# A Mamba block and a mixture of experts on eight cores: the same work in another order, with the gate's silu made from a tanh

## The chip, the cores and the metric

The kernel runs on all eight NeuronCores of one Trainium2 chip. Each core takes 128 of the 1024 rows; no core talks to another. The metric is the device time of the slowest core, in microseconds (us), median of several executions. Times of instructions come from one profiled execution, whose slowest core is core 7.

## The reference, cut to what matters

For each of four batches of 256 rows, width 256: a selective scan (Mamba) over the context, added to x with a gate; then a layer norm and a mixture of 32 experts, 8 of them chosen for each row.

```python
def xattn(ctx, z):                       # z is the layer norm of x
    x = ctx @ in_proj_w.T                # 256 channels
    x = silu(causal_conv(x, 4 taps) + conv_b)
    dt_low, B, C = split(x_proj_w @ x)   # 8, 16, 16
    dt = softplus(dt_proj_w @ dt_low + dt_proj_b)
    state = state * exp(dt * A) + (dt * x) * B     # 256 steps in time, 16 states
    y = sum over states of state * C
    return (y + D * x) * silu(z)

x = x + tanh(g_xattn) * xattn(ctx, layernorm(x))
h = layernorm(x)
w = softmax over the 8 largest of h @ gate_w.T, 0 for the others
g, u = h @ w_gate_proj[e].T, h @ w_up_proj[e].T     # 96 units per expert
x = x + tanh(g_ffn) * sum over e of (silu(g) * u * w[e]) @ w_down_proj[e].T
```

## The kernel before, in words

Every engine runs a list written out by hand, in order, and waits on semaphores; nothing reorders it. A core owns 128 times (`T`) of one batch. Channels lie on the partitions in two halves (`H = 2`). Five stages follow one another.

**Start.** SyncE loads all inputs on one queue, in the order of their use: the context and small weights (`first`), the identity, x for the norm (`xzs`), the later small weights, then 8 chunks of expert weights `wgu` (768 KB each) and `wd` in two parts. TensorE begins with `FILL_START` matmuls on zeros (`keep_awake`, L809), which compute nothing. It projects the context (L817), combines the two small projections to one matrix (`Wc`, L822), opens the two sums `pv` with the bias (L825), runs `FILL_CONV` more fillers and then waits for `u` (L832). ScalarE and VectorE make the convolution between them: the first tap on ScalarE (L413), three more on VectorE (L598), of which the second half gets one from ScalarE and GpSimd (L416, L317). VectorE takes the statistics of x ahead of the taps (L587). `u` is tanh and one VectorE operation (L423, L610).

**Softplus.** `dt` comes out of abs, exp, ln on ScalarE and four VectorE operations a half (L637, L620, L626, L633); GpSimd makes `du = dt * u` (L328).

**Scan.** States come in pairs, `STEPS = 8`. Pair 0 is scanned over all 256 times (L665); of the others only the core's own 128 are scanned (L688), from a start value that TensorE makes out of the history: `exponents(s)` (L899) sums the decay, ScalarE takes its exponential `ET` (`hist_decay`, L475), GpSimd multiplies by `duT` (`leave`, L353 and L361), and `states(s)` (L909) adds the products into the drive of the scan. VectorE does drive, scan and product of each pair (L676, L688, L697). `b_rows`, `c_rows` (L872) spread B and C over the partitions, `add_products` (L919) sums y. GpSimd also builds the diagonals that `exponents` needs (`diagonals`, L306).

**Norm and routing.** y times the gate of z (L724), plus x (L727), statistics, `rs2` by ln and exp on ScalarE (L539, L541), `xn` (L734), transposed on TensorE (L975), copied in halves of 16-bit (`xhi`, L544) and rest (`xlo`). `logits` is placed in the first gate product; the softmax weights `we` follow on VectorE (L747 to L762).

**Experts.** 8 chunks of 4 experts, 384 units. Each fp32 weight is split in a high part (`split_high`, ScalarE, L515, both of gate and up at once) and a low part, weight minus high (`split_low`). GpSimd makes the low part of all gate weights and of the first two chunks' up weights (L385); VectorE that of the later up weights (L768). The down weights are split in the same way, high on ScalarE (L526), low on GpSimd (L391), all 8 chunks. TensorE runs gate and up of a chunk together (`gate_up`, L998, L999, L1004), two chunks ahead of `hidden` (transposes, L1013) and `down` (L1024). ScalarE makes silu (L555), with a function table of its own; VectorE multiplies up, weight and silu in four pieces of 96 (`weighted`, L781) and takes the low part of the transposed product (L792). The low parts lie in tiles of the scan stage that are then free (`slot`, `wd_parts`), hence waits such as `S_ready` and `y_added` ahead of a split. The last operation is L798, then one DMA.

## Time and profile before

| what | us |
|---|---|
| median of 3 runs (lowest, highest) | 85.54 (85.37, 85.66) |
| profiled execution, span of the slowest core (7) | 83.5 |
| shortest span of a core | 80.0 |
| busy of core 7: PE, DVE, ACT, POOL | 72.8, 55.0, 51.5, 55.9 |

The median stands 2.04 us above the span of the profiled execution: the time also counts what lies around the first and last instruction. For the profiled execution itself only the span is given, so its own time is taken as that span and the same 2.04 us. "Busy" of PE holds all fillers. In the rows below an L number is a line of the kernel before; PE is TensorE, DVE is VectorE, ACT is ScalarE, POOL is GpSimd.

### The profile page before, as it was taken

How to read it: one execution, taken by the hardware profiler on the slowest of the kernel's cores; microseconds unless marked ns; L12 is line 12 of the kernel's file. 1: busy time of each engine (PE TensorE's matmuls, PEld its weight loads, DVE VectorE, ACT ScalarE, POOL GpSimd, SP SyncE). 2: the span in 40 equal slices, each digit the busy share in tenths (PEclk: the TensorE clock that was granted, in tenths of full speed). 3: DMA queues.
4: the chain of work that ended last, by engine and by line, in shares of the span. 5: the costliest groups of instructions: out<-in, count | busy, mean ns of one | idle time of the engine just before them, and what ended most of it. 6: DMA issues, size and time to landing. Idle time of an engine off the chain costs nothing.

```text
span 83.5 us, 1358 instructions; the slowest of 8 cores (80.0 to 83.5 us)
## 1 busy us (share of the span) xinstructions
PE 72.8 (87%) x433; PEld 51.4 (62%) x433; DVE 55.0 (66%) x119; ACT 51.5 (62%) x105; POOL 55.9 (67%) x61
## 2 busy tenths in 40 slices
PE   5799999998899977999497998979996988979970
PEld 2157437793789967998494336547764656566840
DVE  1017950089986898998976736499987866852640
ACT  3244650493999977559992123999893959544500
POOL 2053693045839999756599990008999999999910
PEclk9999999999999999999965579999999999999999
DMA  2899999999999989920000000000000000000001
GB/s 34 160 243 233 280 315 336 318 309 331 350 342 368 326 304 333 348 77 4 0 8 0 0 0 0 0 0 0 0 0 8 0 0 0 0 0 0 0 0 63
DMA packets 2438, 10.62 MB, mean 127 GB/s; under 512 B 376, under 2 KB 888, under 8 KB 2176
## 3 DMA queue, kind: packets, MB, share of 16 engines
q1 hardware_dynamic: 2416, 10.52, 40.0%
q10 hardware_dynamic: 16, 0.02, 0.3%
q8 instruction: 3, 0.05, 0.2%
q14 instruction: 3, 0.02, 0.1%
HBM read 10.41 MB, written 0.13 MB: 126 GB/s over the span
## 4 chain that ended last, share of the span: by engine, by line
PE 50%; POOL 22%; DVE 10%; ACT 6%; issue 5%; DMA 4%; DVEq 0%
PE ps L809 12%; DVE X L688 6%; POOL X L385 6%; POOL ET L385 6%; PE ps L899 5%; POOL dA L391 5%; DMA pk<-first 4%; PE ps L909 4%; POOL diagA L391 4%; PE ps L1024 4%; PE ps L919 3%; PE ps L832 3%; PE ps L817 3%; PE ps L822 2%; DVE X L697 2%
## 5 line engine op out<-in xcount | busy, mean ns | idle before, releaser
L809 PE MATMUL ps<-zeros 128*128 128x512 bf16 x37 | 14.4, 533 | 0.9 <-POOL zeros L295 0.9
L385 POOL TENSOR_TENSOR early<-wgu,early 128x768 f16<-128x768 f32 x6 | 9.7, 1642 | 7.8 <-ACT early L515 7.8
L306 POOL TENSOR_TENSOR diagA<-ident,Aneg 128x256 f32<-128x256 f32 x14 | 8.2, 615 | 3.9 <-DVE Aneg L583 3.9
L781 DVE SCALAR_TENSOR_TENSOR softplus<-ps,we,softplus 128x96 f32<-128x96 f32 x32 | 7.9, 307 | 2.6 <-PE ps L1004 1.5
L688 DVE TENSOR_TENSOR_SCAN X<-dA,ps 128x512 f32<-128x512 f32 x7 | 8.5, 1217 | 1.5 <-PE ps L909 1.4
L361 POOL TENSOR_TENSOR ET<-ET,duT 128x512 f32<-128x512 f32 x6 | 7.6, 1273 | 2.0 <-ACT ET L475 2.0
L809 PEld LDWEIGHTS ps<-zeros 128*128 128x128 bf16 x37 | 4.5, 128 | 7.2 <-issue 5.5
L481 ACT ACTIVATE dA<-dt,Aneg 128x127 f32<-128x127 f32 x28 | 8.9, 389 | 0.0
L909 PEld LDWEIGHTS ps<-Bh,ET 128*128 128x128 f32 x56 | 7.6, 199 | 0.3
L792 DVE TENSOR_TENSOR hT<-ps,hT 128x384 f16<-128x384 f32 x8 | 4.4, 553 | 4.4 <-ACT hT L561 4.4
L391 POOL TENSOR_TENSOR dA<-wd,dA 128x768 f16<-128x768 f32 x4 | 7.3, 1821 | 0.0
L899 PE MATMUL ps<-diagA,tail 128*128 128x256 f32 x28 | 7.3, 382 | 0.0
L909 PE MATMUL ps<-Bh,ET 128*128 128x1 f32 x56 | 7.0, 245 | 0.0
L919 PE MATMUL ps<-ident,X 128*128 128x128 f32 x32 | 5.9, 316 | 1.0 <-DVE X L697 1.0
L555 ACT ACTIVATE softplus<-ps 128x384 f32<-128x384 f32 x8 | 3.9, 491 | 4.6 <-PE ps L1004 4.6
L391 POOL TENSOR_TENSOR diagA<-wd,diagA 128x768 f16<-128x768 f32 x4 | 6.6, 1638 | 0.0
L475 ACT ACTIVATE ET<-ps 128x512 f32<-128x512 f32 x7 | 4.2, 594 | 3.2 <-PE ps L899 3.0
L515 ACT ACTIVATE early<-wgu 128x1536 f16<-128x1536 f32 x4 | 5.9, 1475 | 0.0
L676 DVE TENSOR_TENSOR ps<-du,ps 128x512 f32<-128x512 f32 x7 | 4.8, 692 | 1.1 <-DVE X L688 0.5
L998 PE MATMUL ps<-early,xhi 128*128 128x384 f16 x16 | 5.2, 326 | 0.3 <-ACT xhi L544 0.3
L999 PE MATMUL ps<-early,xhi 128*128 128x384 f16 x16 | 5.2, 326 | 0.0
L919 PEld LDWEIGHTS ps<-ident,X 128*128 128x128 f32 x32 | 4.1, 163 | 1.8 <-DVE X L697 1.8
(155 smaller groups left out, 172.1 us busy)
## 6 DMA issues: line engine op xcount, KB each, us to landing
wgu<-w_gu SPq DMA_DIRECT2D x8, 768.0 KB, 17.6
wd<-w_dn SPq DMA_DIRECT2D x2, 1536.0 KB, 20.0
pk<-first SPq DMA_DIRECT2D x1, 280.0 KB, 3.5
xzs<-xz SPq DMA_DIRECT2D x1, 256.0 KB, 5.1
pk<-later SPq DMA_DIRECT2D x1, 193.0 KB, 4.4
xrs<-xr SPq DMA_DIRECT2D x1, 128.0 KB, 15.1
out<-softplus SPq DMA_DIRECT2D x1, 128.0 KB, 1.7
ident<-eye SPq DMA_DIRECT2D x1, 64.0 KB, 3.3
```

Source lines behind the costliest of these rows:

```text
L306: nc.gpsimd.tensor_tensor(diagA[:, h, i:i + PAIR, :], ident[:, :].unsqueeze(1).to_broadcast([P, PAIR, P]), Aneg[:, h * NS + PAIR * s:h * N ...
L361: nc.gpsimd.tensor_tensor(ET[:, s - 1, :, :, :], ET[:, s - 1, :, :, :], duT[:, :].rearrange("p (h d) -> p h d", h=H).unsqueeze(2).to_broad ...
L385: nc.gpsimd.tensor_tensor(lo.rearrange("p k c -> p (k c)"), wgu[:, c, w, :, :].rearrange("p k c -> p (k c)"), hi.rearrange("p k c -> p (k ...
L391: nc.gpsimd.tensor_tensor(wd_parts(c)[:, 1, :, :], wd[:, c * CM:(c + 1) * CM, :], wd_parts(c)[:, 0, :, :], ALU.subtract).then_inc(low_down, 1)
L481: ins = nc.scalar.activation(dA[:, n - PAIR, h, 1:], dt[:, h, T + 1:], ACT.Exp, scale=Aneg[:, h * NS + n:h * NS + n + 1])
L515: nc.scalar.activation(slot(c)[:, 0, :, :, :].rearrange("p w k c -> p (w k c)"), wgu[:, c, :, :, :].rearrange("p w k c -> p (w k c)"), ACT ...
L688: nc.vector.tensor_tensor_scan(X[:, n, :, :].rearrange("p k h t -> p (k h t)"), dA[:, n, :, :].rearrange("p k h t -> p (k h t)"), drives(s ...
L781: ins = nc.vector.scalar_tensor_tensor(hh[:, c % 2, units], U(c)[:, units], we[:, n:n + 1], sg[:, c % 2, units], ALU.mult, ALU.mult)
L809: ins = mm(ps[:, bank, :], zeros[:, :].to_broadcast([P, P]), zeros[:, :].to_broadcast([P, 512]), start=True, stop=True, skip_group_check=True)
L899: return mm(args(s)[:, h * PAIR * P:(h + 1) * PAIR * P], tail[:, h, :], diagA[:, h, i:i + PAIR, :].rearrange("p k d -> p (k d)"), start=Tr ...
L909: ins = mm(drives(s)[:, j * T:j * T + 1], ET[:, s - 1, h, k, :], Bh[:, n:n + 1], start=False, stop=True, skip_group_check=True)
L919: ins = mm(Y[:, h * P:(h + 1) * P], tile, ident[:, :], is_transpose=True, start=False, stop=True, skip_group_check=True)
```

## The change

The new kernel computes the same function. What it alters, by stage (line numbers of the new kernel in brackets):

- **Start.** 8 fillers ahead of the projection in place of 6, and 2 ahead of `u` in place of 8. `dtw` has 128 rows in place of 8, zero but for the first 8; VectorE clears it, and ScalarE issues its DMA behind that. The second tap of the second half goes to VectorE. The statistics of x move behind `u`; the normalization of z moves to GpSimd, into the scan.
- **Softplus.** The two `1 + exp` go to GpSimd, `rest` stays in PSUM. The flag of the first half of the sequence is multiplied into `u` (`uh`) in place of `Bh` and `dA0`, which takes two operations out of VectorE's way.
- **Scan.** TensorE issues `states(s + 1)` ahead of the other work of step s; the sums of D times u and `exponents(3)` come behind `states(1)`. GpSimd takes two low splits of chunk 0 between its products, ScalarE the high split of chunk 0.
- **Norm.** The 10 fillers behind the scan are spread over five waits, and 3 in place of 1 stand in the last two steps.
- **Experts.** `ACT.Silu` becomes tanh of half the argument on ScalarE (L580) and `(tanh + 1) * g` on VectorE (L779), with the factor 0.5 in the routing weights. The function table with exp and tanh is loaded by hand ahead of `xhi` (L569); no load remains between the routing's exponential and the gate. All low splits of gate and up move to GpSimd; the down weights of chunks 0 and 1 are no longer split, but used as fp32 with an unsplit product (`WHOLE = 2`, L1047). TensorE puts `gate(c + 2)` ahead of `hidden(c)`. The copy `x2` moves to the end of ScalarE's list.

```diff
-FILL_START, FILL_CONV, FILL_U, FILL_SOFTPLUS, FILL_DT, FILL_STEP, FILL_NORM = 6, 8, 0, 4, 2, 1, 10
+FILL_START, FILL_CONV, FILL_U, FILL_SOFTPLUS, FILL_DT, FILL_STEP, FILL_NORM = 8, 2, 1, 2, 3, 3, 2
+
+WHOLE = 2
...
-        dtw = sb("dtw", [RANK, 3, DI])
+        dtw = sb("dtw", [P, 3, DI])
...
+
+                pool.wait_ge(dt_ready, h + 1)
+                pool.wait_ge(uh_ready, 1)
+                nc.gpsimd.tensor_tensor(du[:, h, 0:T], dt[:, h, 0:T], uh[:, h, :], ALU.mult)
+                nc.gpsimd.tensor_tensor(du[:, h, T:], dt[:, h, T:], u[:, h, T:], ALU.mult).then_inc(du_ready, 1)
+
             pool.wait_ge(ident_in, 16)
             pool.wait_ge(A_ready, 1)
-            diagonals(1)
-
-            pool.wait_ge(tap0_done, H)
-            pool.wait_ge(tap1_done, 1)
-            nc.gpsimd.tensor_tensor(ch[:, 1, :], ch[:, 1, :], t1[:, :], ALU.add).then_inc(tap01_done, 1)
-
+            for s in range(1, 5):
+                diagonals(s)
...
+            one_plus(0)
+            one_plus(1)
             pool.wait_ge(pow_set, 1)
...
-            def split_low(c, w, ready):
+            def normal_z(h):
+                pool.wait_ge(z_rstd, 1)
+                pool.wait_ge(z_mean, H)
+                pool.wait_ge(xz_in, 16)
+                nc.gpsimd.tensor_scalar(zn[:, h, :], xzs[:, h, 0:T], mv1[:, h, 0:1], rs1[:, h:h + 1], ALU.subtract,
+                                        ALU.mult).then_inc(zn_ready, 1)
+
+            def split_low(c, w):
 
                 pool.wait_ge(high_done, c + 1)
                 hi, lo = slot(c)[:, 0, w, :, :], slot(c)[:, 1, w, :, :]
                 nc.gpsimd.tensor_tensor(lo.rearrange("p k c -> p (k c)"),
                                         wgu[:, c, w, :, :].rearrange("p k c -> p (k c)"),
-                                        hi.rearrange("p k c -> p (k c)"), ALU.subtract).then_inc(ready, 1)
+                                        hi.rearrange("p k c -> p (k c)"),
```

```diff
+            leave_both(3)
+            diagonals(7)
+            leave_both(4)
+            split_low(0, 0)
+            leave_both(5)
+            split_low(0, 1)
+            leave_both(6)
+            leave_both(7)
+            pool.wait_ge(z_sigmoid, 1)
+            pool.wait_ge(zn_ready, H)
+            nc.gpsimd.tensor_tensor(sz[:, :, :], zn[:, :, :], ez[:, :, :], ALU.mult).then_inc(sz_ready, 1)
+            split_low(1, 0)
+            split_low(1, 1)
+            split_low(2, 0)
+            split_low(2, 1)
+            split_low(3, 0)
+            split_low(3, 1)
+            for c in range(WHOLE, CHUNKS):
+                split_low_down(c)
                 if c + 2 < CHUNKS:
-                    split_low(c + 2, 0, low_gate)
-                split_low_down(c)
+                    split_low(c + 2, 0)
+                    split_low(c + 2, 1)
 
         @block.scalar
         def _(act):
-            act.dma_start(dtw[:, :], dt_w).then_inc(dtw_in, 16)
+            act.wait_ge(dtw_clear, 1)
+            act.dma_start(dtw[0:RANK, :, :], dt_w).then_inc(dtw_in, 16)
             act.wait_ge(first_in, 16)
             nc.scalar.activation(tg[:, :], c1("g"), ACT.Tanh).then_inc(tg_ready, 1)
```

```diff
+            own_decay(6)
+            own_decay(7)
+            hist_decay(4)
             split_high(0)
+            own_decay(8)
+            own_decay(9)
+            hist_decay(5)
+            act.wait_ge(zn_ready, H)
+            nc.scalar.activation(ez[:, :, :], zn[:, :, :], ACT.Exp, scale=-1.0).then_inc(ez_done, 1)
+            own_decay(10)
+            act.wait_ge(ez_done, 1)
+            nc.scalar.activation(ez[:, :, :], ez[:, :, :], ACT.Ln, bias=1.0).then_inc(ez_log, 1)
+            own_decay(11)
+            hist_decay(6)
+            act.wait_ge(ez_log, 1)
+            nc.scalar.activation(ez[:, :, :], ez[:, :, :], ACT.Exp, scale=-1.0).then_inc(z_sigmoid, 1)
+            own_decay(12)
+            own_decay(13)
+            hist_decay(7)
+            own_decay(14)
+            own_decay(15)
+            split_high(1)
+            split_high(2)
             act.wait_ge(tg_ready, 1)
             act.wait_ge(szT_psum, 1)
...
-            split_high(2)
+            split_high(3)
 
             act.wait_ge(eps_set, 1)
             act.wait_ge(x_mean, 1)
...
             nc.scalar.activation(xnT[:, 0, :], pxT(0), ACT.Copy).then_inc(xnT_kept, 1)
...
-                nc.scalar.activation(sg[:, c % 2, :], G(c), ACT.Silu).then_inc(silu_done, 1)
+                nc.scalar.activation(sg[:, c % 2, :], G(c), ACT.Tanh, scale=0.5).then_inc(gate_tanh, 1)
...
             silu(0)
-            split_high_down(1)
+            split_high_down(2)
             silu(1)
-            split_high(3)
             for c in range(CHUNKS):
                 keep_hidden(c)
                 if c + 2 < CHUNKS:
                     silu(c + 2)
                 if c + 4 < CHUNKS:
                     split_high(c + 4)
-                if c + 2 < CHUNKS:
-                    split_high_down(c + 2)
+                if c + 3 < CHUNKS:
+                    split_high_down(c + 3)
+                if c == CHUNKS - 3:
+                    act.wait_ge(xn_ready, 1)
+                    nc.scalar.activation(x2[:, :], xp, ACT.Copy).then_inc(x2_kept, 1)
```

```diff
-
             dve.wait_ge(conv_half, 1)
             for h in range(H):
                 dve.wait_ge(tap0_done, h + 1)
-                if h == 1:
-                    dve.wait_ge(tap01_done, 1)
-                for k in range(1 + h, TAPS):
-                    n = (TAPS - 2) * h + k
-                    if k > 1 + h:
-                        dve.wait_ge(tap_done, n - 1)
+                for k in range(1, TAPS):
+                    if k > 1:
+                        dve.wait_ge(tap_done, (TAPS - 1) * h + k - 1)
                     nc.vector.scalar_tensor_tensor(ch[:, h, :], proj(h)[:, k:k + L], cwh[:, h, k:k + 1], ch[:, h, :],
                                                    ALU.mult, ALU.add).then_inc(tap_done, 1)
-                    if h == 0 and k <= H:
...
-            nc.vector.tensor_scalar(we[:, :], em, rden[:, 0:1], None, ALU.mult).then_inc(we_ready, 1)
-
...
             dve.wait_ge(we_ready, 1)
+
+            def twice_silu(c):
+                dve.wait_ge(gate_tanh, c + 1)
+                nc.vector.scalar_tensor_tensor(sg[:, c % 2, :], sg[:, c % 2, :], 1.0, G(c), ALU.add,
+                                               ALU.mult).then_inc(silu_done, 1)
+
             def weighted(c):
+                twice_silu(c)
                 dve.wait_ge(up_ready, c + 1)
                 dve.wait_ge(silu_done, c + 1)
                 if c >= 2:
```

```diff
+            both_exponents(3)
 
             for s in range(1, STEPS):
-                if s + 2 < STEPS:
-                    for h in range(H):
-                        ins = exponents(s + 2, h)
-                    ins.then_inc(args_ready, 1)
-                states(s)
-                if s in (2, 4):
-                    b_rows(s // 2 + 1)
+                if s + 1 < STEPS:
+                    states(s + 1)
                 if s in (2, 4, 6):
                     c_rows(s // 2)
-                if s == 5:
+                if s in (1, 3):
+                    b_rows((s + 3) // 2)
+                if s + 3 < STEPS:
+                    both_exponents(s + 3)
+                if s == 6:
                     pe.wait_ge(sz_ready, 1)
...
+
+            keep_awake(4, FILL_NORM)
+            pe.wait_ge(yz_ready, 1)
+            keep_awake(4, FILL_NORM)
+            pe.wait_ge(xp_ready, 1)
+            keep_awake(4, FILL_NORM)
+            pe.wait_ge(x_stats, 1)
+            keep_awake(4, FILL_NORM)
+            pe.wait_ge(x_log, 1)
             keep_awake(4, FILL_NORM)
...
                 pe.wait_ge(hT_kept, c + 1)
+                if c < WHOLE:
+                    pe.wait_ge(wd_in[c * 2 // CHUNKS], 16)
+                    for i in range(CM):
+                        ins = mm(O, hT_whole(c)[:, i * P:(i + 1) * P], wd[:, c * CM + i, :], start=False, stop=True,
+                                 skip_group_check=True)
+                    ins.then_inc(down_done, 1)
+                    return
+                pe.wait_ge(low_down, c - WHOLE + 1)
...
+            for c in range(2):
+                gate(c)
+                up(c)
             for c in range(CHUNKS - 2):
+                gate(c + 2)
+                if c == 0:
+                    pe.wait_ge(we_ready, 1)
+                    mm(O, zeros[:, :].to_broadcast([P, P]), zeros[:, :].to_broadcast([P, DI]), start=True, stop=True,
+                       skip_group_check=True)
                 hidden(c)
-                gate_up(c + 2)
+                up(c + 2)
                 if c == CHUNKS - 3:
                     hidden(CHUNKS - 2)
                 down(c)
```

GpSimd's list in the expert stage, in the kernel before, from its last `leave` (L361) on:

```order
L361 TENSOR_TENSOR ET<-ET,duT 128x512 x3
L385 TENSOR_TENSOR early<-wgu,early 128x768 x5
L391 TENSOR_TENSOR diagA<-wd,diagA 128x768
L385 TENSOR_TENSOR early<-wgu,early 128x768
L391 TENSOR_TENSOR dA<-wd,dA 128x768
L385 TENSOR_TENSOR ET<-wgu,ET 128x768
L391 TENSOR_TENSOR diagA<-wd,diagA 128x768
L385 TENSOR_TENSOR ET<-wgu,ET 128x768
L391 TENSOR_TENSOR dA<-wd,dA 128x768
L385 TENSOR_TENSOR X<-wgu,X 128x768
```

And now, from the same place (L366 is `leave`, L382 the low split of gate or up, L389 that of down, L311 the diagonals):

```order
L311 TENSOR_TENSOR diagA<-ident,Aneg 128x256 x2
L366 TENSOR_TENSOR ET<-ET,duT 128x512
L382 TENSOR_TENSOR early<-wgu,early 128x768
L366 TENSOR_TENSOR ET<-ET,duT 128x512
L382 TENSOR_TENSOR early<-wgu,early 128x768
L366 TENSOR_TENSOR ET<-ET,duT 128x512 x2
L411 TENSOR_TENSOR sz<-zn,ez 128x256
L382 TENSOR_TENSOR early<-wgu,early 128x768 x6
L389 TENSOR_TENSOR diagA<-wd,diagA 128x768
L382 TENSOR_TENSOR ET<-wgu,ET 128x768 x2
L389 TENSOR_TENSOR dA<-wd,dA 128x768
L382 TENSOR_TENSOR ET<-wgu,ET 128x768 x2
```

Two gate or up splits stand in the scan stage, all of the up splits are in this list, and the first down split is that of chunk 2.

TensorE's list between the first `exponents` and the second `states`, before (L899 `exponents`, L872 rows of B and C, L947 D times u, L909 `states`, L919 products into y):

```order
L899 MATMUL ps<-diagA,tail 128x256 x2
L872 MATMUL ps<-bc,selT 128x128 x6
L899 MATMUL ps<-diagA,tail 128x256 x2
L872 MATMUL ps<-bc,selT 128x128 x4
L943 MATMUL ps<-zeros 128x256
L947 MATMUL ps<-diagD,u 128x128 x2
L899 MATMUL ps<-diagA,tail 128x256 x2
L909 MATMUL ps<-Bh,ET 128x1 x4
L919 MATMUL ps<-ident,X 128x128 x4
L899 MATMUL ps<-diagA,tail 128x256 x2
L909 MATMUL ps<-Bh,ET 128x1 x4
```

And now (L907 `exponents`, L878 rows, L922 `states`, L959 D times u, L932 products):

```order
L907 MATMUL ps<-diagA,tail 128x256 x2
L878 MATMUL ps<-bc,selT 128x128 x10
L907 MATMUL ps<-diagA,tail 128x256 x2
L922 MATMUL ps<-Bh,ET 128x1 x4
L955 MATMUL ps<-zeros 128x256
L959 MATMUL ps<-diagD,u 128x128 x2
L907 MATMUL ps<-diagA,tail 128x256 x2
L922 MATMUL ps<-Bh,ET 128x1 x4
```

`states(1)` stands directly behind `exponents(2)`; the clearing of Y, D times u and `exponents(3)` follow it, and `states(2)` no longer waits behind `add_products(0)`.

## Rows read from the trace of the kernel before

**Rows 1.** Spans and granted TensorE clock, two of the eight cores.

```profile
core 2: 80.0 us, clock 0.954
...
core 7: 83.5 us, clock 0.957
```

**Rows 2.** Chain that ended last, core 7: start us, us, what.

```profile
13.62 2.42 PE ps L832 x8
...
46.02 3.71 PE ps L809 x10
...
75.02 0.32 PE ps L998
```

**Rows 3.** TensorE timeline, core 7, start: start us, us, engine line op xcount [idle before <-releaser].

```profile
4.29 2.09 PE L817 MATMUL ps<-pk 128*128 128x259 f32 x4 [0.67 <-DMA pk<-first]
```

**Rows 4.** TensorE timeline, core 2, start.

```profile
3.69 1.45 PE L817 MATMUL ps<-pk 128*128 128x259 f32 x4
...
10.42 1.97 PE L832 MATMUL ps<-u,WcT 128*128 128x256 f32 x8 [1.51 <-DVE u L610]
```

**Rows 5.** VectorE timeline, core 7, start and scan stage.

```profile
6.78 0.75 DVE L587 BATCH_NORM_STATS2 st<-xzs 128x6 f32<-128x256 f32 x2 [1.97 <-DMA xzs<-xz]
...
8.94 0.99 DVE L598 SCALAR_TENSOR_TENSOR ch<-ps,cwh,ch 128x256 f32<-128x256 f32 x2
...
27.35 1.22 DVE L688 TENSOR_TENSOR_SCAN X<-dA,ps 128x512 f32<-128x512 f32 x1 [1.01 <-PE ps L909]
...
29.91 1.21 DVE L688 TENSOR_TENSOR_SCAN X<-dA,ps 128x512 f32<-128x512 f32 x1
...
43.11 1.22 DVE L688 TENSOR_TENSOR_SCAN X<-dA,ps 128x512 f32<-128x512 f32 x1 [0.40 <-PE ps L909]
...
46.06 0.43 DVE L724 TENSOR_TENSOR ps<-ps,szT 128x256 f32<-128x256 f32 x1 [0.88 <-PE ps L919]
```

**Rows 6.** TensorE timeline, core 7, ahead of the first states.

```profile
25.40 1.03 PE L899 MATMUL ps<-diagA,tail 128*128 128x256 f32 x4
26.27 0.95 PE L909 MATMUL ps<-Bh,ET 128*128 128x1 f32 x8
```

**Rows 7.** The page's costliest groups: busy us, mean ns of one, idle before.

```profile
L361 POOL TENSOR_TENSOR ET<-ET,duT 128x512 f32<-128x512 f32 x6 | 7.6, 1273 | 2.0 <-ACT ET L475 2.0
```

**Rows 8.** ScalarE timeline, core 7, norm and routing.

```profile
48.07 0.20 ACT L541 ACTIVATE rs<-lv 128x1 f32<-128x1 f32 x1
49.88 0.28 ACT L544 ACTIVATE xhi<-ps 128x128 f16<-128x128 f32 x1 [1.61 <-PE ps L975]
...
52.37 1.28 ACT L555 ACT_TABLE_LOAD   x1
53.67 0.49 ACT L555 ACTIVATE softplus<-ps 128x384 f32<-128x384 f32 x1
```

**Rows 9.** GpSimd timeline, core 7, expert stage.

```profile
56.72 1.64 POOL L385 TENSOR_TENSOR early<-wgu,early 128x768 f16<-128x768 f32 x1 [6.58 <-ACT early L515]
...
60.64 2.36 POOL L385 TENSOR_TENSOR ET<-wgu,ET 128x768 f16<-128x768 f32 x1
...
74.73 1.64 POOL L391 TENSOR_TENSOR dA<-wd,dA 128x768 f16<-128x768 f32 x1
```

**Rows 10.** VectorE timeline, core 7, expert stage.

```profile
55.21 0.94 DVE L768 TENSOR_TENSOR early<-wgu,early 128x768 f16<-128x768 f32 x1
...
57.53 1.65 DVE L768 TENSOR_TENSOR early<-wgu,early 128x768 f16<-128x768 f32 x1
...
77.17 0.99 DVE L781 SCALAR_TENSOR_TENSOR softplus<-ps,we,softplus 128x96 f32<-128x96 f32 x4 [1.53 <-PE ps L1004]
...
80.83 0.48 DVE L798 SCALAR_TENSOR_TENSOR softplus<-ps,tg,x 128x256 f32<-128x256 f32 x1 [0.94 <-PE ps L1024]
```

**Rows 11.** Windows of 1 us, core 7: us, then busy of each engine, PEclk, DMA.

```profile
40.00:41.00 1.00, 0.16 (x3) 0.16 (x4) 1.00 (x3) 1.00 (x3) 0.50 (x1) 1.00 0.00 0
...
42.00:43.00 1.00, 1.00 (x8) 1.00 (x8) 0.69 (x1) 1.00 (x3) 1.00 (x2) 0.60 0.00 0
```

292 lines of the change are left out of this document (124 added, 168 removed).

## The prediction

> **What bounds the kernel now.** I read the spans of the cores first: they run from 80.0 to 83.5 us with the same list of work on each, and the slowest, core 7, is profiled as slow at the start already [rows 1]. The timelines of TensorE on a slow and on a quick core show why. On core 7 the projection waits 0.67 us for the context and then takes 2.09 us; on core 2, where the data came 0.6 us earlier and TensorE had hardly stopped, the same four passes take 1.45 us [rows 3, 4]. That is TensorE's lower level (1.2 GHz) against a change to the upper one (2.4 GHz) on the way. Core 7 stays low through its 8 fillers, so `pv` (L832) ends only at 16.04; on core 2 it starts at 10.42, when `u` comes, and ends at 12.4 [rows 2, 4]. So on most cores the start hangs on the clock and on fillers, not on data.
>
> Next the chain of waits and VectorE's timeline. In the scan VectorE is nearly full: scan to scan takes 2.56 us where nothing is late (29.91 less 27.35), but it waits 1.01 us for TensorE ahead of the first and 0.40 ahead of the last [rows 5]. Around 42 us TensorE's granted clock falls to the lower level, after a second in which it was busy 0.16 [rows 11]; the fillers behind the scan then take 0.37 us each and stand in the chain [rows 2]. In the expert stage GpSimd is the chain: from 56.72 it never stops, and TensorE takes each gate product as its low split comes [rows 9].
>
> **The change, part by part.** All times are those of core 7's profiled execution. Its span is 83.5 us; with what lies around, that is the 85.54 us of the median.
>
> *Start.* The 8 fillers last 6 x 0.44 = 2.7 us plus 0.9 and reach to 4.4, past the data at 4.29: 0.1 us lost, but TensorE no longer stops, and core 2 says that the clock then rises during the projection. I take that for all eight cores. VectorE waited 1.97 us for x ahead of the taps and started them at 7.45; with the statistics moved behind `u` it starts at about 6.2 (first tap on ScalarE). That is 1.2 earlier, less one tap more (0.50, half of 0.99), plus three small operations of 0.1 that leave the gap [rows 5]. Core 2's first `pv` matmul stood at 10.42; now 9.5, and with 1.97 us of work and one filler `pv` ends at 11.7 in place of 16.04: **-4.3**. Bounds: -4.6 if the taps start at once, -1.0 if the clock stays low (rival A). Clearing `dtw` has no row; by VectorE's 768-column operation it takes at most 0.94 [rows 10] and at least nothing. The DMA behind it is then at most 1.1 late; core 2 read `dtw` at 5.1, now it is needed at about 6.0, and what depends on it (`WcT`) only at 9.5, so 3 us cover it.
>
> *Softplus to the first scan.* `states(1)` started at 26.27, directly behind `exponents(3)`, which took 0.87 (to the next start) [rows 6]; it now goes ahead of that and of D times u (0.45). VectorE loses two small operations and is ready well before. What is late next is GpSimd's first product, which ended at 25.7 and whose inputs move by 0.15 only, because 3 fillers between the transposes keep TensorE's part of the chain. `S` is then ready at 26.0 in place of 27.35: **-1.35**. Bounds: -1.0 (only the wait goes) and -2.1 (GpSimd is early too).
>
> *Scan.* Before, first to last scan took 43.11 - 27.35 = 15.76 us. Five steps of 2.56 and one without a drive (1.95) make 14.75 [rows 5]: **-1.0**, as `states` now stands first in each step. The cover is GpSimd: from the first to the last `leave` it has 7 products of at most 1.27 [rows 7], diagonals 1.2, D 0.6, two parts of z (0.5 each at most) and two splits of 1.64 [rows 9], 14.9 us in all, from 24.2 to 39.1; the last scan wants it at 39.8. If a ScalarE input holds it up by more than 0.7, the excess is paid in full. From the last scan's start to the gate of y 2.95 us pass [rows 5], part of it at the lower clock; with TensorE busy to the end I take **-0.5** (bounds 0 and -0.6).
>
> *Norm.* From 46.06 [rows 5] to `xhi` at 49.88 [rows 8] it is 3.82. The fillers end sooner, but the table load comes next: `rs2` ends at 48.27, plus 1.28 for the load, plus 0.05, gives 3.54 [rows 8]: **-0.3**. The load at 52.37 is gone: the first gate activation followed it at 53.67 [rows 8], now it goes at about 52.4. The Trainium skill (ScalarE: Activation LUTs, What ACT_TABLE_LOAD costs) adds a drain of about 1.38 us to a load of 1.28, so 2.66 for a switch; by it the norm would get 1.1 longer in place of 0.3 shorter. The trace speaks against it, as the activation starts 0.02 behind the load; see rival C.
>
> *Experts.* Relative to `xhi`: before, GpSimd started its last run at +6.84 (56.72), when the high split of chunk 3 was done, and had chunk 7's gate part at +24.85 (74.73) [rows 8, 9]. Now chunks 0 to 3 are split beforehand, and GpSimd waits for the high split of chunk 4. ScalarE does it behind the first `keep_hidden`, and that needs VectorE's weighted product: weights ready at about +3.4, the new operation 0.55 (384 columns: between the 0.25 of a 96-column piece and the 0.94 of 768 [rows 10]), the product 0.99, so +5.05; then TensorE's `gate(2)` is still running to +5.7, transposes, copy and tanh to +7.1, split 1.48: **+8.6**. From there 11 splits (four chunks' gate and up, three of down) until chunk 7's up part. Their price: 1.64 as in rows 9, started every 1.60, since the 2.36 of others fell beside VectorE's own split, which goes [rows 9, 10]. 8.6 + 17.6 = +26.2 in place of +24.85: **+1.35**. Behind it only one product, not two, is left: from 75.02 two products took to 77.17 [rows 2, 10], one is 0.98 of that: **-1.0**. The rest, to the last operation at 80.83 and 2.67 us to the end, stays. So the whole expert stage comes out about even (+0.35): the load and VectorE's splits bought nothing there, since GpSimd took the work. The late `x2`, `szT` and the unsplit down products lie beside it and cost nothing; TensorE has 3.3 us of work in GpSimd's 4.8 a chunk.
>
> Sum: -4.3 - 1.35 - 1.0 - 0.5 - 0.3 + 1.35 - 1.0 = -7.1. Span 76.4 us; time 85.54 - 7.1 = **78.4 us**. By ends of the unknown costs: 77.2 to 79.8.
>
> **The rivals.**
>
> *A. The clock does not rise at the start on some core.* One core is enough, the slowest counts. For it: six of eight cores stayed low after a stop of about half a us, and nobody here saw 8 fillers. Against: the quick core had a shorter start and rose, and the new one has no stop at all. `pv` then starts behind the fillers at 11.1 and takes 3.9: only 1.0 of the 4.3 is gained, 81.7 us. Chance 0.10.
>
> *B. GpSimd is blocked by VectorE's new operation.* VectorE's split took 0.94 alone and 1.65 beside GpSimd, and GpSimd's 2.36 in place of 1.64: the two took turns [rows 9, 10]. If `(tanh + 1) * g`, or the product behind it, now blocks each of the 11 splits by 0.72, that is +7.9, 86.3 us: slower than before. It decides from 7.1 / 11 = 0.65 us a split. Against: the weighted product at 77.17, with one input in PSUM, ran beside splits that kept 1.64, and so will the new one, whose second input is in PSUM. The Trainium skill (SBUF — State Buffer, Who interferes with whom) has the same rule, that VectorE blocks GpSimd with two SBUF inputs and not with one; by it the rival is empty. Chance 0.03.
>
> *C. The switch of tables costs more than its load.* As above with 2.66 in place of 1.28: +1.4, 79.8 us. Chance 0.03.
>
> *D. The clock falls behind the scan as before.* For it: the drop came after an idle second [rows 11], and TensorE still waits for every product. Against: the idle of 1.3 us ahead of the last rows of C is gone, and 6 fillers stand in the last two steps. Price: the 0.5 of the scan's end, and 10 fillers of 0.37 to 0.43 end 0.7 later than the load would: +1.2, 79.6 us. Chance 0.12.
>
> **How the numbers follow.** The forecast has 0.72: 78.4 us. A measurement of this kernel can tell about 0.3% (0.26 us) from no change, and that is meant below. The range 76.9 to 81.2 holds the forecast with its bounds, C and D, and reaches half-way into a partial A; what is outside is full A and B and an overrun on both sides. Faster: all cases but B and a rest of 0.01 unknown, 0.95; same 0.01; slower 0.04.
>
> **What would show it.** Right: the projection at 4.4 and `pv` ended near 11.7 on every core, spans of the cores within 1 us; scan to scan 2.56 with no wait on TensorE from about 21.7; granted clock 1.00 through the norm; one table load between `rs2` and `xhi`; GpSimd idle twice in the expert stage (for the high down split, then for the high split of chunk 4), then 11 splits of 1.6 without a stop. Wrong: fillers of 0.44 us past 8 us (A), splits over 2 us (B), more than 1.3 us from load to `xhi` (C), a granted clock of 0.5 in the norm (D), or GpSimd idle in the last 17 us, which would mean that the chain runs through ScalarE or TensorE instead.

## The result and the profile after

| what | us |
|---|---|
| before, median of 4 runs beside it (lowest, highest) | 85.60 (85.37, 85.76) |
| after, median of 4 runs (lowest, highest) | 81.26 (81.14, 81.44) |
| ratio, 95% interval | 0.951 (0.946 to 0.956) |
| profiled execution: time, span of the slowest core (4) | 81.33, 79.5 |

The forecast was 78.4 us with a range to 81.2: the sign is right, but of 7.1 us only 4.3 came, and the time lies just outside the range. Where executions of a kernel were disturbed, with one die of the chip at a lower clock for much of the run, they are left out of its ratio. The spans and granted clocks of four cores:

```profile
core 0: 79.4 us, clock 0.978
core 1: 77.9 us, clock 1.000
...
core 4: 79.5 us, clock 0.979
...
core 7: 78.7 us, clock 0.999
```

Two cores stand apart (before, the spans ran from 80.0 to 83.5, [rows 1]): those on which the granted clock fell once. The other six lie between 77.9 and 78.7. TensorE's timeline of core 4 at the start:

```profile
4.30 2.09 PE L824 MATMUL ps<-pk 128*128 128x259 f32 x4
6.19 1.30 PE L828 MATMUL ps<-dtw 128*128 128x256 f32 x4
...
9.74 1.10 PE L839 MATMUL ps<-u,WcT 128*128 128x256 f32 x4 [0.95 <-DVE u L625]
```

Against [rows 3] the projection has no idle time ahead of it. It still takes 2.09, as at the lower level, but the next product changes to the upper one (1.30 in place of 2.07), `pv` starts when `u` comes and ends at 11.92 (start and length of its second part), not 16.04. On the other cores `pv` ends between 11.10 and 11.75. (The granted clock that the profile records is 1.00 from the start on; the level of these first stretches is read from how long the matmuls take.) VectorE's timeline of the same core, scan and last chunk:

```profile
22.36 1.22 DVE L699 TENSOR_TENSOR_SCAN X<-dA,ps 128x512 f32<-128x512 f32 x1 [0.94 <-ACT dA L503]
...
27.63 0.69 DVE L708 TENSOR_TENSOR X<-X,ps 128x512 f32<-128x512 f32 x1 [0.67 <-PE ps L878]
...
29.99 0.70 DVE L687 TENSOR_TENSOR ps<-du,ps 128x512 f32<-128x512 f32 x1 [0.55 <-PE ps L878]
...
38.21 1.21 DVE L699 TENSOR_TENSOR_SCAN X<-dA,ps 128x512 f32<-128x512 f32 x1
...
41.74 0.43 DVE L735 TENSOR_TENSOR ps<-ps,szT 128x256 f32<-128x256 f32 x1 [1.46 <-PE ps L932]
...
72.69 0.54 DVE L779 SCALAR_TENSOR_TENSOR softplus<-softplus,ps 128x384 f32<-128x384 f32 x1
73.33 0.99 DVE L791 SCALAR_TENSOR_TENSOR softplus<-ps,we,softplus 128x96 f32<-128x96 f32 x4
...
76.93 0.48 DVE L806 SCALAR_TENSOR_TENSOR softplus<-ps,tg,x 128x256 f32<-128x256 f32 x1 [0.89 <-PE ps L1056]
```

These answer to [rows 5, 10]. The scan's own waits (1.01 and 0.40 before) have become 0.94 and none, but there are two new places, 0.67 and 0.55, ahead of a product and of a drive, and the gate of y waits 1.46 in place of 0.88. In the last chunk the new operation L779 stands ahead of the weighted product. Windows of core 4 in that last wait (us, busy of each engine, PEclk, DMA), against [rows 11]:

```profile
37.00:38.00 1.00, 1.00 (x11) 0.94 (x9) 0.90 (x2) 1.00 (x1) 1.00 (x1) 0.72 0.13 35
38.00:39.00 1.00, 1.00 (x4) 0.45 (x3) 1.00 (x2) 1.00 (x3) 1.00 (x2) 0.50 0.00 0
...
40.00:41.00 1.00, 1.00 (x5) 0.42 (x3) 0.28 (x1) 0.00 (x0) 1.00 (x2) 0.57 0.00 0
```

The clock falls at 37.4 and is back before 41; it was lower for 7 us before. ScalarE's timeline of core 4, norm, routing and experts:

```profile
43.74 0.20 ACT L567 ACTIVATE rs<-lv 128x1 f32<-128x1 f32 x1
43.97 1.28 ACT L569 ACT_TABLE_LOAD   x1
45.26 0.28 ACT L571 ACTIVATE xhi<-ps 128x128 f16<-128x128 f32 x1
...
47.41 0.32 ACT L574 ACTIVATE ex<-lg,nmx 128x32 f32<-128x32 f32 x1 [1.71 <-DVE nmx L761]
47.64 0.47 ACT L580 ACTIVATE softplus<-ps 128x384 f32<-128x384 f32 x1
...
52.31 1.49 ACT L514 ACTIVATE ET<-wgu 128x1536 f16<-128x1536 f32 x1
```

As in [rows 8] the load takes 1.28, and the activation behind it starts 0.01 us later; no load follows the exponential. GpSimd's timeline of core 4, against [rows 7, 9]:

```profile
23.36 1.58 POOL L375 TENSOR_SCALAR zn<-xzs,mv,rs 128x128 f32<-128x128 f32 x2
24.91 1.26 POOL L366 TENSOR_TENSOR ET<-ET,duT 128x512 f32<-128x512 f32 x1
...
48.92 1.64 POOL L389 TENSOR_TENSOR diagA<-wd,diagA 128x768 f16<-128x768 f32 x1 [2.30 <-ACT diagA L525]
53.87 3.24 POOL L382 TENSOR_TENSOR ET<-wgu,ET 128x768 f16<-128x768 f32 x2 [3.31 <-ACT ET L514]
...
68.29 3.26 POOL L382 TENSOR_TENSOR X<-wgu,X 128x768 f16<-128x768 f32 x2
```

In the expert stage it stands still twice and then makes the eleven splits up to chunk 7's up part, and two more behind it, without a stop. A split takes 1.62 to 1.67 throughout; the two parts of z take 0.79 each.

### The profile page after: what moved, and what is told of

Its sections match the earlier page's. It is cut to its first block and busy times, and to the rows that moved or that the text cites. A ratio compares the mean times of both kernels' runs of the same rounds, so it can differ in the third digit from the quotient of the medians.

```text
span 79.5 us, 1343 instructions; the slowest of 8 cores (77.9 to 79.5 us)
## 1 busy us (share of the span) xinstructions
PE 70.1 (88%) x428; PEld 49.5 (62%) x428; DVE 50.2 (63%) x116; ACT 49.4 (62%) x102; POOL 61.1 (77%) x70
## 5 line engine op out<-in xcount | busy, mean ns | idle before, releaser
L816 PE MATMUL ps<-zeros 128*128 128x512 bf16 x38 | 13.1, 466 | 1.0 <-POOL zeros L300 0.9
L382 POOL TENSOR_TENSOR early<-wgu,early 128x768 f16<-128x768 f32 x8 | 12.9, 1636 | 0.5 <-ACT early L514 0.5
L311 POOL TENSOR_TENSOR diagA<-ident,Aneg 128x256 f32<-128x256 f32 x14 | 8.1, 609 | 3.9 <-DVE Aneg L612 3.9
L587 ACT ACTIVATE hT<-ps 128x384 f16<-128x384 f32 (+1 forms) x8 | 3.9, 490 | 10.2 <-PE ps L1038 10.2
L382 POOL TENSOR_TENSOR ET<-wgu,ET 128x768 f16<-128x768 f32 x4 | 6.5, 1640 | 3.3 <-ACT ET L514 3.3
L801 DVE TENSOR_TENSOR hT<-ps,hT 128x384 f16<-128x384 f32 x6 | 3.3, 556 | 8.9 <-ACT hT L587 8.9
L922 PEld LDWEIGHTS ps<-Bh,ET 128*128 128x128 f32 x56 | 6.9, 191 | 2.2 <-issue 1.7
L922 PE MATMUL ps<-Bh,ET 128*128 128x1 f32 x56 | 7.2, 247 | 0.8 <-POOL ET L366 0.6
L366 POOL TENSOR_TENSOR ET<-ET,duT 128x512 f32<-128x512 f32 x6 | 7.6, 1268 | 0.3 <-ACT ET L497 0.3
L907 PE MATMUL ps<-diagA,tail 128*128 128x256 f32 x28 | 7.5, 389 | 0.0
L389 POOL TENSOR_TENSOR diagA<-wd,diagA 128x768 f16<-128x768 f32 x3 | 5.0, 1653 | 2.3 <-ACT diagA L525 2.3
L382 POOL TENSOR_TENSOR X<-wgu,X 128x768 f16<-128x768 f32 x4 | 6.5, 1653 | 0.0
L779 DVE SCALAR_TENSOR_TENSOR softplus<-softplus,ps 128x384 f32<-128x384 f32 x8 | 4.4, 547 | 2.6 <-ACT softplus L580 2.5
L1021 PE MATMUL ps<-early,xhi 128*128 128x384 f16 x16 | 5.2, 326 | 0.6 <-ACT xhi L571 0.6
L687 DVE TENSOR_TENSOR ps<-du,ps 128x512 f32<-128x512 f32 x7 | 4.9, 696 | 1.3 <-PE ps L878 0.8
L932 PE MATMUL ps<-ident,X 128*128 128x128 f32 x32 | 5.6, 303 | 0.0
```

The costliest lines, as they stand in the source:

```text
L311: nc.gpsimd.tensor_tensor(diagA[:, h, i:i + PAIR, :], ident[:, :].unsqueeze(1).to_broadcast([P, PAIR, P]), Aneg[:, h * NS + PAIR * s:h * N ...
L366: nc.gpsimd.tensor_tensor(ET[:, s - 1, :, :, :], ET[:, s - 1, :, :, :], duT[:, :].rearrange("p (h d) -> p h d", h=H).unsqueeze(2).to_broad ...
L382: nc.gpsimd.tensor_tensor(lo.rearrange("p k c -> p (k c)"), wgu[:, c, w, :, :].rearrange("p k c -> p (k c)"), hi.rearrange("p k c -> p (k ...
L816: ins = mm(ps[:, bank, :], zeros[:, :].to_broadcast([P, P]), zeros[:, :].to_broadcast([P, 512]), start=True, stop=True, skip_group_check=True)
L907: return mm(args(s)[:, h * PAIR * P:(h + 1) * PAIR * P], tail[:, h, :], diagA[:, h, i:i + PAIR, :].rearrange("p k d -> p (k d)"), start=Tr ...
L922: ins = mm(drives(s)[:, j * T:j * T + 1], ET[:, s - 1, h, k, :], Bh[:, n:n + 1], start=False, stop=True, skip_group_check=True)
```

## The experiments

Sixteen kernels ran. So that they can be compared on cores whose start differs, four stretches are read from each trace, always from the rows of one core: from the end of `pv` to the start of the last scan, from there to the gate of y, from the gate of y to `xhi`, and from `xhi` to the start of the last operation. In the kernels of the table with the changed start all cores agree in them within 0.05 us (but for one core of best_d, whose clock fell at 21.5 us), except for the second, which has two values, with the clock up and with it down. The four of the kernel before are core 7's; on its other cores the first is 27.08 to 27.78 and the third 3.28 to 4.02, as the clock falls there at another place.

| kernel | time | pv to last scan | to gate of y: up, down | to xhi | to last op |
|---|---|---|---|---|---|
| before | 85.6 | 27.07 | –, 2.95 | 3.82 | 30.95 |
| after | 81.26 | 26.29 | 2.60, 3.53 | 3.52 | 31.67 |
| own Silu again | 80.47 | 26.29 | 2.60, 3.53 | 3.28 | 31.16 |
| before, with tanh | 86.26 | (start differs) | –, 2.95 | 3.52 | 31.78 |
| high split moved | 78.73 | 26.30 | 2.60, 3.51 | 3.52 | 29.20 |
| no fillers between transposes | 80.46 | 25.47 | 2.60, 3.51 | 3.52 | 31.67 |
| rows of B, C first | 81.12 | 25.57 | 2.60, 4.08 | 3.52 | 31.67 |
| part of z moved | 81.09 | 25.95 | 2.60, 3.58 | 3.52 | 31.67 |
| fillers in the scan | 80.67 | 26.30 | 2.60, – | 3.52 | 31.67 |
| best_a | 77.13 | 24.74 | 2.60, 4.07 | 3.28 | 28.69 |
| best_b | 75.91 | 24.86 | 2.60, – | 3.28 | 28.68 |
| best_c | 74.93, 75.90 | 24.88 | 2.60, – | 3.28 | 27.81 |
| best_d | 75.44 | 25.36 | 2.60, – | 3.28 | 27.81 |

**What the tanh costs: one part undone, and one part alone.**

```diff
-                nc.scalar.activation(sg[:, c % 2, :], G(c), ACT.Tanh, scale=0.5).then_inc(gate_tanh, 1)
+                nc.scalar.activation(sg[:, c % 2, :], G(c), ACT.Silu).then_inc(silu_done, 1)
...
-            nc.scalar.preload_act_table_set("exp_and_others")
...
-                twice_silu(c)
```

> The changed kernel with the gate's silu as ScalarE's own Silu again: no tanh, no (tanh + 1) * g on VectorE, no load by hand ahead of the second split, no factor 0.5. Theory: the redesign is everything and the tanh next to nothing. A table load of 1.28 us comes back between the routing's exponential and the first silu, but VectorE's weights are ready only about 0.9 us behind that exponential, so the first weighted product is some 0.3 us later at most; against that xhi no longer waits for the load (0.4 us back) and each of eight chunks loses 0.55 us of VectorE's work that lies beside GpSimd's splits. Expected 81.3 us, within 0.3 of the changed kernel. Rival: the load stands on the path to the high split of chunk 4, GpSimd starts its last run 1.3 us later, and the kernel takes 82.5.

Measured: 80.47 us (80.40 to 80.53), ratio to before 0.943 (0.939 to 0.947). The kernel is 0.8 faster without the tanh, outside what either theory said. ScalarE's timeline of core 4:

```profile
43.73 0.28 ACT L570 ACTIVATE xhi<-ps 128x128 f16<-128x128 f32 x1 [1.07 <-PE ps L989]
...
46.22 1.28 ACT L579 ACT_TABLE_LOAD   x1
47.51 0.49 ACT L579 ACTIVATE softplus<-ps 128x384 f32<-128x384 f32 x1
...
50.02 0.49 ACT L586 ACTIVATE hT<-ps 128x384 f32<-128x384 f32 x1 [0.90 <-PE ps L1031]
```

The load is back behind the exponential, and the copy of the first transposed product still waits 0.90 for TensorE: the load costs nothing there. The high split of chunk 4 ends 8.54 us behind `xhi` in both kernels. What the tanh costs is 0.24 ahead of `xhi` (3.52 to 3.28; ScalarE's load ends later than TensorE's transposes) and 0.51 at the end (31.67 to 31.16), where L779 stands ahead of the last product with nothing beside it. Sum 0.75, of 0.79 measured.

The other way round, the kernel before with the tanh alone:

```diff
+            nc.scalar.preload_act_table_set("exp_and_others")
             act.wait_ge(xnT_psum, 1)
...
-                nc.scalar.activation(sg[:, c % 2, :], G(c), ACT.Silu).then_inc(silu_done, 1)
+                nc.scalar.activation(sg[:, c % 2, :], G(c), ACT.Tanh, scale=0.5).then_inc(gate_tanh, 1)
...
+                twice_silu(c)
```

> The kernel before with nothing changed but the gate: tanh of half the argument, (tanh + 1) * g on VectorE, the factor 0.5 in the weights, the table with exp and tanh loaded by hand ahead of the wait for the transposed xn. In the kernel before, GpSimd's last run starts when ScalarE has made the high split of chunk 3, behind the load of 1.28 us and two silus. Theory: that split and with it the whole run come about 1.2 us earlier, as the load lies in a wait of 1.61: 84.3 us. Rival: GpSimd's run starts earlier, but VectorE now has 0.55 us more a chunk beside its own split and its four products and becomes the bound: no change, 85.3.

Measured: 86.26 us (85.81 to 86.48), ratio 1.010 (1.007 to 1.013): 1% slower, little but clear of the interval. The rival had the right mechanism and too small a price. VectorE's timeline of core 2:

```profile
61.46 2.00 DVE L770 TENSOR_TENSOR ET<-wgu,ET 128x768 f16<-128x768 f32 x1
63.39 0.54 DVE L777 SCALAR_TENSOR_TENSOR softplus<-softplus,ps 128x384 f32<-128x384 f32 x1
...
65.39 1.99 DVE L770 TENSOR_TENSOR ET<-wgu,ET 128x768 f16<-128x768 f32 x1
```

GpSimd's run starts 1.0 us earlier behind `xhi`, as the theory said, but VectorE now has no pause between its operations. A chunk takes it 3.93 (65.39 less 61.46), its split 2.0 in place of 0.94 alone [rows 10]. In the kernel before a chunk took 3.92 as well, but by GpSimd's list, and VectorE waited 0.8 to 1.0 us in each. So it starts its last split at 23.6 behind `xhi` in place of 22.0, and the stretch from `xhi` to the last operation grows by 0.83.

**The two waits of GpSimd in the expert stage.**

```diff
             silu(1)
+            split_high(4)
             for c in range(CHUNKS):
                 keep_hidden(c)
...
-                if c + 4 < CHUNKS:
-                    split_high(c + 4)
+                if c + 5 < CHUNKS:
+                    split_high(c + 5)
```

> The changed kernel with the high split of chunk 4 moved up in ScalarE's list, from behind the first kept product to behind the second tanh, and those of chunks 5 to 7 one place each. Theory: ScalarE is idle from 49.7 to 51.6 us, long enough for that split (1.48); GpSimd then goes on without its wait of 3.31 us for it, but first the down split of chunk 2, so its run ends about 2.7 earlier: 78.6 us, and GpSimd's only idle is the one for the down split. Rival: TensorE, which has about 3.3 us of work in each of GpSimd's 4.8, or the buffers of the low parts (a low split into a buffer still read) hold the run back, and at most 1 us is gained: 80.3.

Measured: 78.73 us (78.70 to 78.78), 2.5 faster than the changed kernel, ratio to before 0.922 (0.918 to 0.927). GpSimd's timeline of core 2:

```profile
48.80 1.65 POOL L389 TENSOR_TENSOR diagA<-wd,diagA 128x768 f16<-128x768 f32 x1 [2.29 <-ACT diagA L525]
50.99 3.25 POOL L382 TENSOR_TENSOR ET<-wgu,ET 128x768 f16<-128x768 f32 x2 [0.55 <-ACT ET L514]
54.49 1.64 POOL L389 TENSOR_TENSOR dA<-wd,dA 128x768 f16<-128x768 f32 x1 [0.25 <-ACT dA L525]
```

The wait of 3.31 is 0.55. `xhi` to the last operation shrinks by 2.47, the time by 2.53: GpSimd's start is what sets the end, and one line in ScalarE's list sets GpSimd's start.

**The start.** Six fillers again ahead of the projection (`FILL_START` 8 to 6), in the changed kernel:

> The changed kernel with 6 fillers ahead of the projection in place of 8. Theory: the fillers end at about 3.6 us, the context comes at about 4.3 on the later cores, and a stop of 0.6 us keeps the clock low there through the projection and until pv: at least one core has its pv at 14 to 16 us in place of 11.8 and the time is 83 to 84.5. Rival: the clock rises with the projection all the same, since the 128 rows of dtw, the fillers ahead of u and the earlier taps are what moved it: 81.3.

Measured: 81.74 us (81.63 to 81.86), 0.5 slower. The theory's stop came, its price did not. TensorE's timeline of core 7:

```profile
4.34 2.10 PE L824 MATMUL ps<-pk 128*128 128x259 f32 x4 [0.72 <-DMA pk<-first]
...
10.11 1.02 PE L839 MATMUL ps<-u,WcT 128*128 128x256 f32 x4
```

This core stayed at the lower level until 9.6, like core 7 before [rows 3], and still has its `pv` at 12.22: with 2 fillers in place of 8 ahead of `u`, such a start costs 0.3 us in `pv` and 0.5 in the time, not 3.3. Core 0 did the same; on the other six the clock rose by the second product although TensorE had stopped for up to 0.5 us. The rival was nearly right. And the change's fillers alone (`FILL_START, FILL_CONV` = 8, 2) in the kernel before:

> The kernel before with the change's fillers at the start and nothing else: 8 in place of 6 ahead of the projection, 2 in place of 8 ahead of u. Theory: six fillers fewer ahead of the sums pv, on the cores where they ran at 0.43 us each, are what the start gained, with the clock's rise second; on core 7 pv would end at 12.5 to 13 us in place of 16.04 and the slowest core gains about 3 us: 82.3. Rival: the start gained by the statistics moved behind u and by the 128 rows of dtw, and the fillers alone give less than 1 us: over 84.5.

Measured: 85.39 us (84.79 to 86.84), where before had 85.37 beside it: nothing gained. TensorE's timeline of core 7:

```profile
11.39 3.75 PE L832 MATMUL ps<-u,WcT 128*128 128x256 f32 x8 [3.29 <-DVE u L610]
```

The clock is up for the projection (1.38 us), then TensorE waits for `u` and `pv` runs at the lower level, 3.15 to 3.75 us on all eight cores. It starts with `u`, as forecast, but `u` is late: the statistics stand ahead of the taps here, and on this core they wait for x until 7.76 us. `pv` ends at 12.9 to 15.1, and on four cores the clock is then down for 10 us in the scan, which takes 17.0 from first to last. In the changed kernel a wait for `u` of 0.18 to 1.62 us leaves the clock up on all eight. One part left was the 128 rows:

```diff
-                ins = mm(pWc[:, k * DI:(k + 1) * DI], dtw[:, 1, k * P:(k + 1) * P], dtw[:, 0, :], start=True, stop=True)
+                ins = mm(pWc[:, k * DI:(k + 1) * DI], dtw[0:RANK, 1, k * P:(k + 1) * P], dtw[0:RANK, 0, :], start=True, stop=True)
...
-                mm(pv(h), dtw[:, 2, h * P:(h + 1) * P], ones[:, :], start=True, stop=False)
+                mm(pv(h), dtw[0:RANK, 2, h * P:(h + 1) * P], ones[0:RANK, :], start=True, stop=False)
```

> The changed kernel, whose matmuls on dtw and ones read 8 rows again in place of 128 (the other 120 are zero). Theory: what TensorE does ahead of its wait for u decides whether the clock stays up through pv; in the kernel before with few fillers it was down for all of pv (3.2 to 3.75 us in place of 1.97), with the same kind of wait. With 8 rows pv ends at 13.5 or later on most cores and the time is about 83. Rival: the rows do nothing, the filler between the two halves of pv and the earlier u keep the clock up: 81.3.

Measured: 82.39 and 82.98 us, and 84.4 in two runs in which one core at least had its clock down for longer. TensorE's timeline of core 5:

```profile
6.29 1.13 PE L828 MATMUL ps<-dtw 8*128 8x256 f32 x4
...
9.71 2.04 PE L839 MATMUL ps<-u,WcT 128*128 128x256 f32 x4 [0.88 <-DVE u L625]
```

The product takes 1.13 us with 8 rows, as it does with 128 at the upper level; yet on six of eight cores the clock now falls, between 7 and 10 us, and on five `pv` takes 1.5 to 2.0 us longer than in the changed kernel and ends at 13.4 to 13.6. So the clock stays up through `pv` because of the rows that TensorE works on ahead of its wait for `u`, and not because of the longer fillers or the missing stop. What that carries is this part of the start, not all of it (see below).

**The scan's first wait.** `FILL_DT` 3 to 0, no fillers between the two transposes:

> Change: the two groups of 3 fillers between the transposes of dt and du are gone. Theory 2 (the first scan comes 0.6 later than forecast because the chain transposes, ET, leave(1), states(1) is TensorE's and holds 1.3 us of fillers): ET(1) 0.5 to 0.7 earlier, first scan 0.5 earlier, time 80.7 to 80.9. Rival (VectorE's and GpSimd's softplus work sets the first scan): first scan within 0.15, time same. If the clock falls for want of fillers, rows of TensorE double in the scan and the time goes above 82.

Measured: 80.46 us (80.34 to 80.51). VectorE's timeline of core 4:

```profile
21.50 1.22 DVE L699 TENSOR_TENSOR_SCAN X<-dA,ps 128x512 f32<-128x512 f32 x1 [0.47 <-PE ps L922]
...
26.78 0.69 DVE L708 TENSOR_TENSOR X<-X,ps 128x512 f32<-128x512 f32 x1 [0.67 <-PE ps L878]
```

The first scan comes 0.84 us earlier behind `pv` (9.60 in place of 10.44) and all that follows with it. The six fillers stood in the chain to `leave(1)`, and cost more than they held: the clock fell on two to six cores in its four runs, on one to three in those of the changed kernel, and the time is 0.8 shorter all the same.

**The waits inside the scan.** First the order of TensorE's list:

```diff
-                if s + 1 < STEPS:
-                    states(s + 1)
                 if s in (2, 4, 6):
                     c_rows(s // 2)
                 if s in (1, 3):
                     b_rows((s + 3) // 2)
+                if s + 1 < STEPS:
+                    states(s + 1)
```

> Change: in each step TensorE issues the rows of B and C ahead of states(s + 1). Theory 1 (GpSimd's product is late and the rows stand behind it): the rows no longer wait for GpSimd, product(2) starts 0.6 earlier, first to last scan about 15.2, time about 80.6. Rival (rows wait for VectorE anyway): states come later by the rows, first to last scan 15.9 to 16.3, time same or 0.3 longer. The second stall, 0.55 ahead of the drive behind scan 3, should stay under both, as it has no waiting row that explains it.

VectorE's timeline of core 4:

```profile
26.20 0.68 DVE L708 TENSOR_TENSOR X<-X,ps 128x512 f32<-128x512 f32 x1
...
28.56 0.69 DVE L687 TENSOR_TENSOR ps<-du,ps 128x512 f32<-128x512 f32 x1 [0.55 <-PE ps L878]
```

The wait of 0.67 is gone, the one of 0.55 stays, and `pv` to the last scan is 0.72 shorter. The time is 81.12 us (80.98 to 81.33) all the same: the clock fell on four cores (one to four in its runs), and on those the gate of y comes 4.08 behind the last scan. The gain was given back there. Then GpSimd's order: z's two parts from ahead of `leave(3)` to behind it, and, in another kernel, only one of them, to the idle time ahead of `leave(1)`:

```diff
             leave_both(2)
-            normal_z(0)
-            normal_z(1)
             leave_both(3)
+            normal_z(0)
+            normal_z(1)
```

> Change: GpSimd's two normalizations of z stand behind leave(3), not ahead of it. Theory 1 (the scan lost its forecast 1.1 us because the two take 1.6 us on GpSimd, hold up leave(3), thus states(3), thus the rows of C that TensorE issues behind it, and the product waits 0.67): the wait of 0.67 ahead of product(2) goes, first to last scan falls from 15.85 to about 15.2 us, the time from 81.3 to about 80.6. Rival (TensorE's own work and its order of rows behind states sets the scan, GpSimd beside it): first to last scan stays within 0.2 of 15.85 and so does the time.

```diff
             diagonals(6)
+            normal_z(0)
             pool.wait_ge(duT_kept, 1)
             leave(1)
...
             leave_both(2)
-            normal_z(0)
             normal_z(1)
```

> The changed kernel with the first half of z's normalization (0.79 us) moved ahead of GpSimd's first product, where it stood idle for 1.11 us. Theory: the wait of 0.67 ahead of the second product is GpSimd's lateness with the third product, so it goes: first to last scan 15.2 in place of 15.85 us, first scan where it was, about 80.7. Rival: the wait stays at over 0.5 us, and with it 15.85, because the rows of C stand behind the states in TensorE's list whatever GpSimd does: 81.3.

The first was worse than both theories: 82.40 us at best, five of six runs at 85.7 to 86.0. On core 4, whose clock stayed up, the wait of 0.67 became 0.31, but the fourth product now waits 0.96, because the z parts make the next two `leave` late, and first to last scan takes 16.77 in place of 15.85. In one of the longer runs the clock fell as early as 31 us on three cores and stayed down for 13. The second gave half of what was hoped. GpSimd's timeline of core 2:

```profile
23.78 1.28 POOL L366 TENSOR_TENSOR ET<-ET,duT 128x512 f32<-128x512 f32 x1 [0.40 <-ACT ET L497]
```

`leave(3)` no longer waits for GpSimd's own work but 0.40 for ScalarE's exponential, VectorE's wait is 0.32 in place of 0.67, and the scan is 0.34 shorter. Both causes count: TensorE's order puts the rows of C behind `states(3)`, and 0.6 us too much of z's work made that wait long. Its time tells what the clock costs: 80.06 us in the run where no core fell, 80.89 to 81.34 in the three where one to five did.

**The clock in the scan.** Without the fillers in the last two steps (`FILL_STEP` 3 to 0):

> Change: no fillers in the last two steps of the scan. Theory 3 (the end of the scan is 1.1 us longer than forecast since the granted clock falls on some cores in spite of the fillers, and then 6 fillers at the lower clock stand ahead of the last products): from last scan to the gate of y 2.9 or less on every core, the slowest core 0.3 to 0.6 shorter if the clock falls no later in the norm, time 80.7 to 81.1. Rival (the fillers keep the clock on most cores): without them the clock falls on all eight, the norm and the first products run low, time 81.5 to 82.5.

Measured: 81.91 us (81.76 to 82.07), within the rival's range. Spans of two cores:

```profile
core 1: 79.6 us, clock 0.957
...
core 4: 80.3 us, clock 0.892
```

Seven of eight cores fell behind 36 us, for 3.4 to 6.8 us, as the rival had it. But that alone costs nothing new: cores 1 to 3, which only fell, end at 79.2 to 79.6, like the two of the changed kernel (79.4 and 79.5), as the six fillers no longer stand in the chain (3.01 to the gate of y in place of 3.53). The profiled run is longer because cores 4 to 7, one die, had a mean granted clock of 0.81 from 51 us on, which took 0.73 us more from `xhi` to the last operation; the slowest core has such a mean (0.89 over the whole run) in all four runs. No run tells whether the missing fillers bring that on, and `best_c` below has cores at 0.82 to 0.84 with its fillers in place. So what these six fillers are worth stays open. And with one filler more in each of steps 1 to 5:

```diff
                     keep_awake(4, FILL_STEP)
+                else:
+                    pe.wait_ge(ET_ready, s + 2)
+                    keep_awake(4 + (s + 1) % 2, 1)
```

> The changed kernel with one filler more at the end of each of the scan's steps 1 to 5, where TensorE stood still for 0.2 us or more. Theory: the fall of the granted clock at 36 to 37 us, on two of the eight cores of the changed kernel (79.4 and 79.5 us, the others 77.9 to 78.7) and on all of the kernel before, follows from how little TensorE does in the scan; with the fillers no core falls, and the time is that of the cores that stayed up, about 80.2. Rival: the clock falls all the same, and each filler that is not hidden makes its step 0.2 us longer: 81.3 to 82.3.

Measured: 80.67 us (80.44 to 80.90). The lowest clock and the longest span:

```profile
core 5: 78.0 us, clock 1.000
core 6: 79.1 us, clock 0.996
```

No core falls before its last operation, and no step is longer (26.30 in place of 26.29). In the other three executions the lowest mean clock is 0.995, where a core that fell once has 0.978. The time gains 0.6 and not the 0.93 that a fall costs, as core 6, the slowest now, had the latest start: its `pv` ended at 12.14.

**Together.** `best_a` has Silu, `FILL_DT` 0, the rows first, and two high splits moved further up:

```diff
             split_high(3)
+            split_high(4)
...
             nc.scalar.activation(xnT[:, 0, :], pxT(0), ACT.Copy).then_inc(xnT_kept, 1)
+            split_high_down(2)
```

> Four edits at once: ScalarE's own Silu again, no fillers between the two transposes, the rows of B and C ahead of the states, and two high splits moved into ScalarE's idle time: that of chunk 4 to behind the high split of chunk 3, ahead of the norm, and that of chunk 2's down weights to behind the transposed xn. Theory: GpSimd then never waits for long and its run of splits ends some 6 us earlier, so TensorE is the bound of the expert stage: from the second split of xn to the end 28.1 us in place of 31.7. Sum from the changed kernel: -0.8 (Silu), -0.8 (fillers), -0.7 (rows), -3.1 (splits) = 75.9 us. Rival: the run of low splits is held by the high splits of chunks 5 to 7, which still wait for the kept products, and the time is that of the earlier trial with one moved split, less the other three: 76.5 to 77.5.

> The same four edits and, with them, the one filler at the end of each of the scan's steps 1 to 5. Theory: as no core's clock falls, this is about 1 us faster than the one without them: 74.9. Rival: the fillers delay the states, whose wait already sets several steps, and it is as slow or slower: 76 to 77.

Measured: 77.13 us (76.98 to 77.20), ratio 0.903 (0.897 to 0.910), and 75.91 (75.79 to 76.15), 0.890 (0.886 to 0.895). The fillers again pay, by 1.2: they cost 0.12 up to the last scan and save the 1.47 of a fall (4.07 less 2.60). That TensorE would be the bound was wrong; the rival's mechanism was right in that GpSimd still waits, though for chunk 3's high split of down weights and not for the gate and up ones of chunks 5 to 7: `xhi` to the last operation is 28.68. Its timeline of core 7 in `best_b`:

```profile
47.62 3.25 POOL L382 TENSOR_TENSOR ET<-wgu,ET 128x768 f16<-128x768 f32 x2
52.14 1.65 POOL L389 TENSOR_TENSOR dA<-wd,dA 128x768 f16<-128x768 f32 x1 [1.27 <-ACT dA L525]
```

So the next down split was moved as well, `split_high_down(3)` to behind `silu(1)`:

> The fastest trial so far with the high split of chunk 3's down weights moved into ScalarE's idle time behind the second silu, and the later ones one place up. Theory: GpSimd's last wait (1.27 us, for that split) goes, its run ends 1.2 us earlier, and TensorE, which waited 0.6 us for it in the last chunks, is the bound: 75.3 us, from xhi to the last operation 28.1 in place of 28.68. Rival: the split delays ScalarE's copy of the first transposed product, so that the high split of chunk 5 is later, and nothing is gained: 75.9.

Measured: 74.93 and 75.90 us (two more runs, with two and four cores at a granted clock of 0.82 to 0.84, took 86.6). `xhi` to the last operation is 27.81, GpSimd's run of splits has no stop, and TensorE has no wait of note from 44 us on: now TensorE is the bound. Last, z's part was moved in this one too:

> The last combined trial with, in addition, the first half of z's normalization ahead of GpSimd's first product. Theory: the wait ahead of the second product has one cause, a list in which the rows of C stand behind a late product of GpSimd; with the rows ahead of the states it is gone already, so moving z's part adds nothing: last scan 24.9 us behind pv as before, 75.2 us. Rival: GpSimd's lateness costs elsewhere too, and 0.3 us more is gained: 74.9.

Measured: 75.44 us, median of six (75.38 to 76.64), ratio 0.886 (0.881 to 0.891). Nothing is gained in the scan, as the theory had it, and a little is lost: `pv` to the last scan 25.36 in place of 24.88, as without the fillers between the transposes GpSimd has no idle time for z there. The clock fell on one core in two of its six runs (76.36 and 76.64), on that of the profile at 21.5 us, ahead of the first of the five fillers. `best_b` and this one are the results to rely on.

## Why the prediction was right and wrong

The sign was right and the sum fell short by some 3 us. It ran along one chain, core 7's. The same chain on core 4, in order:

- **Start: -4.3 forecast, -4.1 measured. Size right, one reason of three wrong.** Core 7 of the kernel before:

```profile
10.03 3.59 PE L809 MATMUL ps<-zeros 128*128 128x512 bf16 x8
13.41 2.63 PE L832 MATMUL ps<-u,WcT 128*128 128x256 f32 x8
...
9.85 0.96 DVE L610 SCALAR_TENSOR_TENSOR u<-ps,ch 128x256 f32<-128x256 f32 x2
```

  The first half of `u` was ready at 10.33 (half of L610), but `pv` began at 13.41, behind eight fillers at the lower level. That is 3.1 of the 4.1. Another 0.6 is the earlier `u`, for which the statistics moved (9.74), and 0.45 the shorter `pv` (2.18 in place of 2.63). The forecast read the fillers and the earlier `u` rightly. What failed is "TensorE no longer stops, and core 2 says that the clock then rises during the projection", as the condition of it all. The clock does rise, during the projection or, on cores 4 and 7, in the product behind it, but with the stop back it rises on six cores too and the kernel loses only 0.5. What keeps it up through `pv` is the 128 rows: with 8 the kernel loses 1.1 and 1.7 in its two shorter runs. They were costed only for their clearing (0.70 us, in the bound of 0 to 0.94) and their DMA (one core waited 1.16 us for it, covered as said). Rival A gave `pv` 3.9 at the lower level. That length came, but in other kernels, 3.75 in `before_fill` and 3.85 in `dtw8`; behind 2 fillers a start at the lower level as such costs 0.3 to 0.5.
- **Softplus to the first scan: -1.35 forecast, -0.87 measured** (11.31 to 10.44). GpSimd's first product ended 9.65 behind `pv`, where the forecast had it (25.7 less 16.04), three fillers a pair and all. The step that failed is the one behind it, "`S` is then ready at 26.0": 0.3 us were given to what TensorE still had to do for `states(1)`, and from the product's end (21.57) to the scan (22.36) it took 0.79. That the fillers between the transposes stand in this chain was known to the forecast; that they are not worth it was not, and without them 0.84 come back.
- **Scan: -1.0 forecast, +0.09 measured** (15.85 in place of 15.76). "Five steps of 2.56 and one without a drive" assumed no wait. Two remain, 0.67 and 0.55. The first comes from the term "two parts of z (0.5 each at most)", which measured 0.79 each, together with the order of TensorE's list, which was read only for what `states` gained by going first and not for the rows of C now queued behind it. The cover was added up as a whole (14.9 us of work in 15.6), and it held as a whole, as GpSimd's last product (34.50 and 1.28) ended 2.4 us ahead of the last scan; what failed was one product in its middle. The second wait, 0.55, stands in the kernel before too, ahead of its fourth drive, and the forecast passed over it:

```profile
31.66 0.69 DVE L676 TENSOR_TENSOR ps<-du,ps 128x512 f32<-128x512 f32 x1 [0.55 <-DVE X L688]
```

- **Last scan to the gate of y: -0.5 forecast, +0.58 measured** on the cores that set the time, -0.35 on the others. This is rival D, at 0.12 the likeliest of the four, in part: the clock fell on 2 of 8 cores, for 3.4 us. What the forecast held against it had come (no idle second ahead of the last rows of C, TensorE busy 0.79 or more of every microsecond from 28 us on, six fillers), and the clock fell all the same. That its price was near (1.1 in place of 1.2) is luck: it took 0.5 at the end of the scan and 0.7 in the norm, and all of the 1.1 came at the end of the scan; in the norm the clock was up. The chance was far too low, since one core of eight is enough, which the text had said of rival A and not of D.
- **Norm: -0.3 forecast, -0.30 measured.** The load of 1.28 ends 0.24 later than `xhi` could start without it, and sets the 3.52 (forecast 3.54). The 3.82 that this is taken from is core 7's own; on four cores of the kernel before it was 3.28, and measured on those the norm got longer by 0.24. The Trainium skill (ScalarE: Activation LUTs, What ACT_TABLE_LOAD costs) has 2.66 us for a switch of tables, by which `xhi` would start at about 46.6 (an estimate, 43.97 + 2.66). The trace does not agree: `xhi` starts at 45.26, 0.01 behind the load's end, and in `silu_back` (46.22, 1.28, 47.51) and `before_tanh` (48.32, 1.28, 49.61) the next activation is as close. Rival C is out.
- **Experts: +1.35 and -1.0 forecast, +1.4 and -0.7 measured.** High split of chunk 4 ended at +8.54 (forecast +8.6), the run at +26.29 (+26.2). In the tail the forecast took off one product and left out that the new operation, 0.55, now stands ahead of the last one; `silu_back` shows it, 0.51. Against this the tail was 0.2 shorter than forecast otherwise.
- **Rival B did not come:** GpSimd's eleven splits keep their 1.62 to 1.67 beside L779 at 0.55. The Trainium skill (SBUF — State Buffer, Who interferes with whom) has the rule that a VectorE operation with at most one input in SBUF does not hold up GpSimd, and one with two such inputs does. The trace agrees: where VectorE has both inputs in SBUF, as in its own split, both slow down, to 2.0 and 2.37 in the kernel before with the tanh.

Against the forecast these are +0.2, +0.5, +1.1, +1.1, 0 and +0.4 us, 3.2 in all before rounding, less 0.1 for the stretch behind the last operation (2.57 in place of 2.67) and 0.2 as time and span lie 1.83 apart and not 2.04: 81.33 where 78.4 was said. The two steps that count are the scan's one late product and the clock behind it. Of the signs named beforehand, the spans within 1 us (they are 1.6 apart) and the scans 2.56 apart failed; `pv` near 11.7, the clock in the norm, the one load and the eleven splits came. The expert stage coming out "about even", "since GpSimd took the work", was nearly right (+0.7 measured) and hid the larger point: GpSimd's idle 3.31 us was in the forecast, as a price to be paid, and one moved line takes 2.5 of it away.

What stays open: the 0.55 us ahead of the fifth drive (L687). The profile names the rows of B and C (L878), but it is the same with these a place earlier in the list, in the kernel before it stands ahead of the fourth drive, and all inputs that the code waits for are there when the scan before it ends. Nor is it shown what in the 128 rows keeps the clock up, whether the fillers of the last two steps do, and why the clock falls on some cores and not on others with the same list, which differs from run to run. The fp32 down products of chunks 0 and 1 and the splits moved into the scan stage were not tried alone.

## What to carry to other kernels

Add up a cover piece by piece in the order of the list, not as a sum: a queue that has time in total can still be late in the middle, and what was put first pushes something else behind it. Where the slowest of eight cores counts, an event that befalls one core in four decides the time; price its chance for any core. A gain at the start needs its parts told apart: what was in the way (fillers), what came earlier (`u`) and how fast it then ran (the clock). An operation moved to save a table load must be read at the last chunk, where nothing hides it: here the load had cost nothing, and its replacement cost 0.8 us.

## What the runs showed of the hardware

- A product of 256 columns takes 1.13 us for four passes on 8 rows and on 128 at the upper level, but with 8 rows the granted clock fell between 7 and 10 us, ahead of or in the first half of `pv`, on six of eight cores, with 128 on none (`dtw8` against the changed kernel).
- GpSimd takes 0.79 us for 128x128 with two operands that are one value for each partition (L375), 0.40 for 128x256 with two constants.
- One filler (0.22 us) in each of five steps kept the clock up on all cores until the last operation in all of eight runs (`fill_scan`, `best_b`), at 0.12 us or less in the scan; in `best_d`, also with them, one core fell in two of six, and in `best_c` two of four runs had cores at 0.82 to 0.84. Without them at least one core fell in each of the changed kernel's four runs, but in one run of `zn_one` none.
- Two waits that look alike, 0.67 and 0.55 us with the same releaser, can have different causes; only moving the releaser tells.
